# In prefix tiles ScalarE writes the state's operand from PSUM, in place of two GpSimd products

**Profile.** One profiled execution on the slowest core, in us unless ns is written; L12 is line 12 of the kernel. 1 busy time (PEld: TensorE's weight loads), 2 busy tenths in 40 slices (PEclk: granted clock), 3 DMA queues, 4 the chain that ended last, 5 costly groups with the idle time before them and its releaser, 6 DMA issues. The chain is left out here.

```text
span 289.0 us, 3769 instructions; the slowest of 8 cores (283.9 to 289.0 us)
## 1 busy us (share of the span) xinstructions
PE 239.8 (83%) x1153; PEld 184.9 (64%) x1153; DVE 210.1 (73%) x493; ACT 114.1 (39%) x304; POOL 128.7 (45%) x184
## 2 busy tenths in 40 slices
PE   5499989899949979859949939849985998699895
PEld 3497876677638748539638627729854765467683
DVE  5047863448988899888888988986697399965741
ACT  1017221336346436345256237233742455153521
POOL 9100330042634475455465394669268457524200
PEclk9659999999995999968979998986997799979999
DMA  2999600101010010000010000000000000000000
GB/s 67 248 308 291 182 1 2 38 1 38 2 39 0 0 39 2 19 18 0 4 36 2 0 18 2 0 18 2 1 0 0 3 0 0 19 0 20 1 20 18
DMA packets 10660, 10.56 MB, mean 37 GB/s; under 512 B 1808, under 2 KB 10000, under 8 KB 10640
## 3 DMA queue, kind: packets, MB, share of 16 engines
q1 hardware_dynamic: 10208, 9.87, 11.6%
q10 hardware_dynamic: 432, 0.45, 0.9%
HBM read 9.79 MB, written 0.52 MB: 36 GB/s over the span
## 5 line engine op out<-in xcount | busy, mean ns | idle before, releaser
L1113 PE MATMUL ps<-vo,pT 128*128 128x256 f32 (+1 forms) x200 | 47.9, 387 | 1.0 <-ACT pT L555 1.0
L1113 PEld LDWEIGHTS ps<-vo,pT 128*128 128x128 f32 (+1 forms) x200 | 37.5, 195 | 8.6 <-issue 4.0
L1096 PE MATMUL ps<-qk,xT 128*128 128x462 f32 (+1 forms) x96 | 37.1, 508 | 0.6 <-DVE qk L957 0.6
L908 DVE SCALAR_TENSOR_TENSOR xbc<-raw,cols,xbc 128x128 f32<-128x128 f32 x96 | 35.8, 388 | 1.1 <-ACT xbc L647 1.1
L508 POOL TENSOR_TENSOR sc<-sc,sm 128x1232 f32<-128x1232 f32 x8 | 18.0, 2248 | 37.1 <-DVE sm L849 37.1
L1134 PEld LDWEIGHTS ps<-hnT,w_in 128*128 128x128 f32 x180 | 27.0, 230 | 7.4 <-ACT hnT L638 5.3
L1134 PE MATMUL ps<-hnT,w_in 128*128 128x128 f32 x180 | 28.4, 317 | 1.5 <-ACT hnT L638 1.4
L549 ACT ACTIVATE sc<-sc 128x462 f32<-128x462 f32 (+1 forms) x32 | 16.4, 527 | 28.1 <-DVE sc L739 27.7
L1096 PEld LDWEIGHTS ps<-qk,xT 128*128 128x128 f32 x96 | 17.9, 191 | 13.3 <-issue 11.0
L434 POOL TENSOR_SCALAR st<-st 128x1 f32<-128x1 f32 x24 | 5.7, 239 | 44.7 <-ACT junk L592 26.6
L1121 PE MATMUL ps<-ident,hn 128*128 128x128 f32 x16 | 4.1, 346 | 18.6 <-DVE hn L818 18.6
(11 more groups left out here) (170 smaller groups left out, 523.5 us busy)
## 6 DMA issues: line engine op xcount, KB each, us to landing
w_in<-in_in_proj SPq DMA_DIRECT2D x1, 1288.0 KB, 16.7
wk<-in_Wk SPq DMA_DIRECT2D x4, 256.0 KB, 10.4
wqT<-in_WqT SPq DMA_DIRECT2D x1, 1024.0 KB, 11.6
xT<-in_xT SPq DMA_DIRECT2D x8, 128.0 KB, 2.3
wv<-in_Wv SPq DMA_DIRECT2D x1, 1024.0 KB, 11.3
wo<-in_Wo SPq DMA_DIRECT2D x1, 1024.0 KB, 13.3
xb<-in_x SPq DMA_DIRECT2D x8, 128.0 KB, 2.1
w_out<-in_out_proj SPq DMA_DIRECT2D x1, 512.0 KB, 11.9
```

The lines of the kernel that those rows point to most:

```text
L908: i = dve.scalar_tensor_tensor(x, raw[:, j, k - 1:k - 1 + P], cw[:, j, k - 1:k], x, ALU.mult, ALU.add)
L1096: pe.matmul(ps[g][:, 0:w], xT[:, k, :], qk0[:, k, h0 * SK:h0 * SK + w], start=(k == 0), stop=False)
L1113: m = pe.matmul(acc, pT[0:rows, k, :], vo[0:rows, k * D:(k + 1) * D], start=(k == 0), stop=(k == len(kts) - 1))
```

**Timings so far.**

| what | value |
|---|---|
| time, median of 2 runs | 293.65 us (292.55 to 294.75) |
| profiled execution: time, span of its slowest core | 290.83 us, 289.0 us |
| busy over the span: PE, DVE, ACT, POOL | 83%, 73%, 39%, 45% |
| L460 POOL product into `dbxt`, 96 to 172 us | 4 times, mean 1048 ns |
| L461 POOL product of 8 columns, 96 to 172 us | 4 times, mean 814 ns |
| ACT junk L592 <- DVE st L769 (wait of `y0_square`), 96 to 172 us | 9.5 us, 4 times, longest 3.5 |
| DVE h L782 <- POOL st L436 (wait of `y0_norm`), 96 to 172 us | 4.5 us, 4 times, longest 1.1 |
| PE ps L1121 <- DVE hn L818 (wait of `turn_hn`), 96 to 172 us | 10.2 us, 3 times, longest 4.3 |

**Reference program.**

```python
dt = softplus(zxbcdt[..., -H_M:] + dt_bias)          # 8 heads
xBC = silu(conv)                                     # x: 8 heads of 64; B, C: 128
decay = exp(dt * A)
dbx = dt[..., None] * xh
def step(h, inp):
    dec, u, bt, ct = inp
    h = h * dec[:, :, None, None] + u[..., None] * bt[:, None, None, :]
    y = jnp.einsum('bhpn,bn->bhp', h, ct)
    return (h, y)
```

**Modification.** For prefix tiles GpSimd no longer multiplies x by `dt` (`x_dt`) and the product by the decay (`x_tail`), each over 512 columns. It multiplies `dt` and the decay, 8 columns (`x_weight`, placed after `conv_bc`), and ScalarE applies that weight as the scale of eight copies of 64 columns, from the turned x in PSUM straight into `dbxt` (`x_weigh`, placed after `b_move` and ahead of `y0_square`). The copy to `x_tok` (`x_move`) is left out there. Whole tiles keep the old way, and the waits on `dbx_ready` and `dbxt_ready` count whole tiles only.

```diff
@@ -454,10 +455,22 @@
             def x_tail(t):
 
                 e = ecs[:, t % 2]
+                if t < PRE:
+                    return
                 pool.wait_ge(cs_exp, t + 1)
-                pool.wait_ge(dbx_ready, t + 1)
+                pool.wait_ge(dbx_ready, full(t + 1))
                 pool.wait_ge(delta_done, t)
                 pool.tensor_tensor(by_head(dbxt), by_head(dbx[:, t % FULL, :]), per_head(e[:, 1, :]), ALU.mult).then_inc(dbxt_ready, 1)
+                pool.tensor_tensor(e[:, 2, :], e[:, 0, :], e[:, 1, :], ALU.mult).then_inc(total_ready, 1)
+
+            def x_weight(t):
+
+                if t >= PRE:
+                    return
+                e = ecs[:, t % 2]
+                pool.wait_ge(cs_exp, t + 1)
+                pool.wait_ge(a_ready, t + 1)
+                pool.tensor_tensor(e[:, 3, :], dt_a[:, t % 2, 0, :], e[:, 1, :], ALU.mult).then_inc(weight_ready, 1)
                 pool.tensor_tensor(e[:, 2, :], e[:, 0, :], e[:, 1, :], ALU.mult).then_inc(total_ready, 1)
 
             def state_tail(t):
@@ -525,10 +538,10 @@
             pool.wait_ge(ld_small, 32)
             pool.wait_ge(consts, 4)
             steps = [(h_scale, 2), (skip_add, 4), (state_tail, 4), (halo, 2), (residual, 1), (seg_in, 3),
-                     (u_scale, 4), (s0_norm, 0), (conv_bc, 2), (y0_scale, 1), (x_dt, 3), (x_tail, 3), (x2_scale, 4), (x_skip, 3)]
+                     (u_scale, 4), (s0_norm, 0), (conv_bc, 2), (x_weight, 3), (y0_scale, 1), (x_dt, 3), (x_tail, 3), (x2_scale, 4), (x_skip, 3)]
             last_steps = [(h_scale, 2), (state_tail, 4), (skip_add, 4), (halo, 2), (seg_in, 3), (conv_bc, 2), (u_scale, 4), (x_dt, 3),
                           (x2_scale, 4), (x_tail, 3), (x_skip, 3)]
-            whole_only, carried_only = {x_skip, skip_add, seg_in, u_scale, x2_scale}, {x_tail, state_tail}
+            whole_only, carried_only = {x_dt, x_skip, skip_add, seg_in, u_scale, x2_scale}, {x_tail, state_tail}
             run_steps(FIRST, steps, whole_only, carried_only)
             run_steps(SECOND, steps, whole_only, carried_only)
             run_steps(REST, steps, whole_only, carried_only)
@@ -593,9 +606,21 @@
 
             def x_move(t):
                 act.wait_ge(x_turned, t + 1)
-                act.wait_ge(dbx_ready, t)
+                act.wait_ge(dbx_ready, full(t))
                 act.wait_ge(xd_ready, full(t))
                 act.copy(x_tok, x_ps[:, :]).then_inc(x_moved, 1)
+
+            def x_weigh(t):
+
+                if t >= PRE:
+                    return
+                act.wait_ge(x_turned, t + 1)
+                act.wait_ge(weight_ready, t + 1)
+                act.wait_ge(delta_done, t)
+                for hd in range(HM):
+                    of_head = slice(hd * DP, (hd + 1) * DP)
+                    e = act.activation(dbxt[:, of_head], x_ps[:, of_head], ACT.Copy, scale=ecs[:, t % 2, 3, hd:hd + 1])
+                e.then_inc(x_moved, 1)
 
             def b_move(t):
                 act.wait_ge(b_turned, t + 1)
@@ -701,10 +726,10 @@
 
             steps = [(conv_silu, 3), (h_square, 2), (s0_exps_first, 0), (hn_move, 2), (s0_exps_rest, 0),
                      (p0_move, 1), (conv_in_bc, 2), (dt_exps, 2), (u_move, 4), (conv_in_x, 2), (u_square, 4), (gate_tanh, 2),
-                     (p0_move_last, 1), (mask, -1), (x_move, 3), (decay, 3), (b_move, 3), (y0_square, 1), (x2_square, 4),
+                     (p0_move_last, 1), (mask, -1), (x_move, 3), (decay, 3), (b_move, 3), (x_weigh, 3), (y0_square, 1), (x2_square, 4),
                      (seg_exps, 3)]
             carried_only = {b_move}
-            whole_only = {gate_tanh, xn_move, u_square, s1_exps, u_move, seg_exps, p1_move, x2_square}
+            whole_only = {x_move, gate_tanh, xn_move, u_square, s1_exps, u_move, seg_exps, p1_move, x2_square}
             run_steps(FIRST, steps, whole_only, carried_only)
             act.wait_ge(consts, 2)
             moves(range(VT_FILL, QK1_FILL))
@@ -888,7 +913,8 @@
                     i = dve.tensor_scalar(v, v, 0.0, None, ALU.max)
                 elif n == 13:
                     if t > 1:
-                        dve.wait_ge(dbx_ready, t - 1)
+                        dve.wait_ge(dbx_ready, full(t - 1))
+                        dve.wait_ge(weight_ready, min(t - 1, PRE))
                         dve.wait_ge(cs_done, t - 1)
                         dve.wait_ge(seg_ready, full(t - 1))
                     i = dve.scalar_tensor_tensor(dt, q, 2.0, v, ALU.mult, ALU.add)
@@ -1186,7 +1212,7 @@
 
             def add_state(t):
                 pe.wait_ge(b_moved, t + 1)
-                pe.wait_ge(dbxt_ready, t + 1)
+                pe.wait_ge(dbxt_ready, full(t + 1))
                 pe.wait_ge(state_new, t)
                 pe.wait_ge(x_moved, t + 1)
                 pe.wait_ge(raw_moved[0], upto(t + 2))
@@ -1230,7 +1256,7 @@
 
             def mix(t):
 
-                pe.wait_ge(dbx_ready, t + 1)
+                pe.wait_ge(dbx_ready, full(t + 1))
                 pe.wait_ge(cs_exp, t + 1)
                 pe.wait_ge(gm_ready, full(t + 1))
                 pe.wait_ge(y_sum, full(t))
```

More of the change, by code:

```diff
@@ L212, in build @@
         dt_a = sb("dt_a", [P, 2, 2, HM])
-        ecs = sb("ecs", [P, 2, 3, HM])
+        ecs = sb("ecs", [P, 2, 4, HM])
         pT = sb("pT", [P, len(KT0), P])
@@ L292, in build @@
         dbx_ready, dbxt_ready, xd_ready = sem("dbx_ready"), sem("dbxt_ready"), sem("xd_ready")
+        weight_ready = sem("weight_ready")
         y_done, inter_done, delta_done = sem("y_done"), sem("inter_done"), sem("delta_done")
```

**Outcome.** Change in run time: -2.9%.

| what | before | after |
|---|---|---|
| time, median | 292.7 us (289.28 to 296.81, 10 runs) | 283.66 us (281.52 to 286.86, 11 runs) |
| ratio to before | 1 | 0.9705, 95% interval 0.9655 to 0.9755 |
| five iterations from `hn_norm` of tile 1 to that of tile 6, per core | 111.5 to 112.3 us | 102.4 to 106.1 us |
| from there to the end, core 3 | 92.2 us | 92.1 us |

The kernel is 9.0 us faster by the medians; 4.6 us were forecast. In some runs of either kernel one half of the chip is slower; the medians include such runs, the ratio leaves them out and gives 8.6 us. Core 3 is read in both traces; in the trace of after its five iterations are the shortest of the eight cores, so where a core matters the text says what the others show.

The account below looks back on a forecast made before the run. Prefix iterations were taken as bound by VectorE's chain to `hn`, for which TensorE idles. Gain 5.8 us less ScalarE's 1.2 us gives 4.6 us off 293.65: 289.0 us, range 285.0 to 293.0.

Parts of the forecast that it names:

- TensorE waits for `hn`: In a prefix iteration of about 22 us, TensorE idles 4.31 us until VectorE has written the normalised tile `hn`.
- `y0_norm` and `conv_out` were slowed by GpSimd's products: On VectorE in prefix iterations: without the wide products `y0_norm` regains 0.70 us, `conv_out` 0.75 us.
- the term for VectorE: Gain on the chain to `hn`, covered by TensorE's wait: 1.45 us for each iteration, 5.8 us for four.
- the cost on ScalarE: Eight scaled copies, probably 2.1 us, make `y0_square` late by some 0.3 us on average, 1.2 us in all.
- GpSimd's earlier `h_scale`: GpSimd reaches `h_scale` earlier without the products, but VectorE's own order decides there; no gain was counted.
- The case named as the strongest against the change: VectorE slow for another reason, nothing gained; weighing delays `y0_square` 1.5 us each time, 6 us in all, giving 299.7 us.

**Why the prediction had the right direction and half the size.**

The main cause of the measured 9.0 us: in four iterations the way from the start of VectorE's `y0_norm` to the end of its `hn_norm`, for which TensorE stands idle, fell from 4.90 to 3.09 us, because GpSimd no longer runs two products of 128x512 beside it. That is 1.81 us, or 7.2 us for four. In the traces the five iterations that hold these four ways became 7.5 us shorter, as a mean of the eight cores. The other 1.5 us of the medians can't be placed in these two traces; the profiled execution of before, 290.83 us, was itself 1.9 us under that kernel's median. TensorE's clock has a share in the gain, and its size stays open.

The runs put this way, the five iterations and the time side by side. A spare operation writes a column or a tile that nobody reads or waits for; the way is that of one iteration, and the other cores and iterations show it within 0.2 us.

| kernel | us on this way | five iterations, us, mean of eight cores | time, ratio to before |
|---|---|---|---|
| changed | 3.09 | 104.4 | 0.9705 |
| changed, with two spare one-column powers on GpSimd (1.76 us) | 3.69 | 106.9 | 0.9831 |
| changed, with one spare product of 128x512 on GpSimd (1.04 us) | 3.80 | 107.5 | 0.9845 |
| changed, with two spare products of 128x512 | 4.61 | 111.4 | 0.9979 |
| before | 4.90 | 111.9 | 1 |
| changed, with four spare one-column powers (3.01 us) | 4.94 | 113.4 | 1.0022 |

The time follows the length of this way, whatever made it long. From 4.90 to 3.09 us it falls by 0.0295 of 293 us, 8.6 us, which is 1.2 times four iterations' 1.81 us; the five iterations fall by 7.5 us, about what the four ways give.

Point by point:

- That TensorE waits for `hn` and that VectorE's way to it sets this wait was right in three of the four iterations: the wait in the iteration read went from 4.31 to 2.54 us when the way got 1.81 us shorter, and these iterations gained 2.0 to 2.1 us as a mean of the eight cores. In the first of the four the wait was 1.76 us on core 3 and stayed at 1.67 us, and the gain was 0.9 us.
- That `y0_norm` and `conv_out` were slowed by GpSimd's products was right. They fell from 1.19 to 0.48 us and from 1.66 to 0.82 us. With two spare products put back, which nobody waited for, they were 1.19 and 1.66 us again, and the time was back at 293.15 us, beside 293.82 us of the kernel before. The Trainium skill, in "SBUF — State Buffer" under "Who interferes with whom", says that a VectorE instruction with two inputs in SBUF contends with a GpSimd instruction that reads SBUF. Both operations have two such inputs, and the trace agrees for the wide products, by 0.71 and 0.84 us. For narrow operations the runs show otherwise: beside one-column powers, which read SBUF too, the two kept their 0.48 and 0.82 us.
- The step that failed first is the term for VectorE, forecast as 1.45 us for each iteration: it measured 1.81 us. `conv_out` gave 0.84 us, not 0.75; and `hn_norm`, left out of the sum, fell from 0.89 to 0.64 us: it now starts 0.55 us into GpSimd's scaling of the state (`state_tail`), where it started 0.30 us into it. Over four iterations this is 7.2 us, not 5.8.
- The step that failed next is the cost on ScalarE, forecast as 1.2 us because the eight scaled copies make `y0_square` late. The weight product on GpSimd took 0.20 us, not 0.81; that price had been read from a product (L461) that ran beside a slowed `conv_out`, and the same product takes 0.25 us in the changed kernel. The eight copies took 1.75 us, not 2.1. `y0_square` was late only in the first of the four iterations, and there on six cores, by 0.3 to 1.2 us, 0.6 us as a mean of the eight. The forecast's average had hidden that: ahead of `y0_square` ScalarE had been idle for 0.39, 2.93, 2.72 and 3.48 us on core 3, so only the first of the four was far too short. Core 5 of the changed kernel shows it at its worst:

```profile
...
93.36 1.75 ACT L622 ACTIVATE dbxt<-ps,ecs 128x64 f32<-128x64 f32 x8 [0.16 <-POOL ecs L473]
...
93.78 0.48 DVE L802 SCALAR_TENSOR_TENSOR hg<-h,st,rv 128x256 f32<-128x256 f32 x1
...
94.95 0.56 ACT L605 ACTIVATE junk<-h,st 128x256 bf16<-128x256 f32 x1
...
```

  `y0_square` (L605) starts at 94.95 us, behind the eight scaled copies (L622), 1.2 us after `y0_scale` (L802), which needs the same value. On core 3 both start together, at 97.88 us. With these two terms put right the sum gives 6.7 us.
- The third step that failed is one the sum had no term for: TensorE's clock. On core 3 one iteration went from 22.19 us at a mean granted clock of 0.85 to 18.40 us at 1.00, of which only 1.8 us are the shorter chain. TensorE had stood idle for 4.31 us before it, and for 2.54 us in the changed kernel. That wait alone does not decide it: on six other cores of the changed kernel the same iteration, behind a wait of 2.53 to 2.55 us, ran at 0.91. That idle time in these waits costs clock was shown on the kernel before: with spare matmuls in four of the waits and nothing else changed, it took 286.05 us in place of 293.82 us, and three of the five iterations ran at 1.00 on all eight cores. How much of the change's gain is the clock's stays open. With the waits filled on both sides the changed kernel's five iterations were 7.05 us shorter as a mean of the eight cores, and 7.5 us without, so in the traces the clock's share is some half us. By the times the change is worth 5.2 us with filled waits and 8.6 us without, 3.4 us apart, which is hardly more than the intervals of these times allow (3.3 us).
- GpSimd's earlier `h_scale` was given no worth, since VectorE's own order decides when `hn_norm` starts. That was so in the kernel before, but by a hair. In its trace:

```profile
...
122.21 1.05 POOL L460 TENSOR_TENSOR dbxt<-wqT,ecs 128x512 f32<-128x512 f32 x1
...
123.22 0.78 POOL L461 TENSOR_TENSOR ecs<-ecs 128x8 f32<-128x8 f32 x1
...
124.36 0.55 POOL L436 TENSOR_TENSOR st<-st,mhalf 128x1 f32<-128x1 f32 x1
124.62 0.64 DVE L739 TENSOR_TENSOR sc<-ps,mx 128x462 f32<-128x462 f32 x1
124.88 1.04 POOL L469 TENSOR_TENSOR state<-state,ecs 128x512 f32<-128x512 f32 x1
125.18 0.89 DVE L818 TENSOR_SCALAR hn<-h,st 128x256 f32<-128x256 f32 x1
...
```

  `h_scale` ends at 124.36 + 0.55 = 124.91 us (L436), and the shift ahead of `hn_norm` at 125.26 us (L739). So GpSimd, held by `x_dt`, `x_tail` (L460) and a small product (L461), was done only 0.35 us before VectorE, and was a second limit close behind the first. Four one-column powers in place of the products, which left `y0_norm` and `conv_out` fast, brought the whole time back (294.43 us) through it. One spare wide product, which slowed `y0_norm` alone and left GpSimd idle ahead of `h_scale`, took back about half of the gain (ratio 0.9845). So the products cost by both ways at once. That occupied GpSimd alone can keep the whole gain away is shown; that both slowed operations alone would keep most of it is worked out from VectorE's order, with no run of its own.
- The case named as the strongest against the change had VectorE slow for another reason than GpSimd, and `y0_square` late by 1.5 us each time. Neither half came about: the two operations became fast, and `y0_square` was late once, by 1.2 us at most.

**What to carry to other kernels.**

When work leaves GpSimd, look on VectorE for operations that take twice what the same shape takes elsewhere in the trace: they give back their excess, and so does each GpSimd step queued behind that work. Check the second limit as well: here it stood 0.35 us behind the first, so the gain needed both. Where TensorE waits long for such a chain, compare iterations of equal work at different granted clocks; here the clock was worth 2 us in one iteration of core 3, and spare matmuls in the wait alone bought 2.7% of the time (0.9734, interval 0.966 to 0.9809).

**What the runs showed of the hardware.**

A small VectorE operation that started beside a wide GpSimd product lasted until that one was over. In the trace of before:

```profile
...
133.20 2.25 POOL L508 TENSOR_TENSOR sc<-sc,sm 128x1232 f32<-128x1232 f32 x1 [6.40 <-DVE sm L849]
...
133.42 2.05 DVE L878 TENSOR_TENSOR dts<-dts 128x8 f32<-128x8 f32 x1
...
```

A VectorE product of 8 columns (L878) takes 2.05 us and ends at 135.47 us; GpSimd's product of 1232 columns (L508) ends at 135.45 us. Where GpSimd was idle beside it, at 203.56 us, the same line took 0.17 us. Beside one-column powers on GpSimd nothing of the kind was seen: `y0_norm` kept its 0.48 us.

Eight spare matmuls of 256 columns in each of four waits made the kernel 7.8 us faster by its medians, 286.05 beside 293.82 us. The clock went from 0.85 to 1.00 in the iteration read, with TensorE idle for 0.85 to 1.33 us where it had been idle for 4.1 to 5.0 us (core 3, last three of the four waits). The Trainium skill, in "TensorE: Matmul & The Clock Gate" under "What's actually happening", says that "the default state is throttled, and activity releases the throttle". The granted clock in these rows agrees.
